# A four-stage decoder pipeline on one core: the next group's queries and scores placed behind the third coupling cycle, inner projections placed between attention steps

## The chip, the cores and the metric

The kernel runs on one core of a Trainium2 chip. Its engines are PE (TensorE, matrix products), DVE (VectorE), ACT (ScalarE), POOL (GpSimd) and SP (SyncE, which issues DMAs). Each works through a queue of its own, in a fixed order, and they meet only in semaphores. The metric is the device time of one execution in microseconds, lower is better; quoted is the median of several runs.

## What is computed

The reference is a decoder of two layers over 32 sequences of 256 tokens, width 256, with a context of 120 keys for each sequence:

```python
# layer 0
x = LN(x + random_feature_projection(x))       # exp(dot products - correction) times exp(...)
x = LN(x + cross_attention(x, ctx))            # 16 heads of 16, 120 keys
z = x
for _ in range(3):                             # the coupling cycles
    t = sigmoid(gelu_net(z))                   # 256-256-128-64-1
    z = z + (0.1 + range * (0.7 * global_net(mean(x)) + 0.3 * t - 0.5) * 2) * twist(z)
x = LN(x + z)
# layer 1
u, g = split(x @ W_in.T);  u = silu(conv4(u) + conv_b)
h = exp(-softplus(u) * exp(A_log)) * h + u * u     # scan over 256 tokens, 512 channels x 16 states
x = LN(x + (u * sum(h) * silu(g) + D * u) @ W_out.T)
x = LN(x + (gelu(x @ ctx.T) * (x @ ctx.T)) @ ctx)
e = argmax(router(x));  x = LN(x + p_e * (x @ E[e] + b[e]))   # 8 experts
```

It is cut and paraphrased here; for what follows the number and order of the operations matter. All is float32 but for a small split of the maxima into bf16 parts.

## The kernel before

The 32 sequences are 16 groups (G) of two (512 tokens). A group goes through four stages, each in another turn, so that a turn works on up to five groups at once, named by their role: `nxt` (random features, keys, values, first norm), `f` (front: attention, three coupling cycles, ln2, ln3), `m` (inner projections, convolution, 64 state scans), `b` (back: last chunk of the scans, ln4, gated context, ln5, router, places), and `e` (experts for rows sorted by expert). There are 19 turns: 0, 1, 2 fill the pipeline, a hardware loop runs turns 3 to 14, turns 15, 16 and 17 to 18 drain it. Behind them a tail handles what is left in the experts' regions, in five rounds (`ROUNDS`), with rows and weights fetched by SP (`fetch_tail`).

Each engine has its own `turn`: PE's `turn` (a list of calls), DVE's, ACT's and POOL's `turn_`. The order of the calls is written out by hand, and it alone sets what stands behind what. The scans are the thread through it. `PLAN` has 68 entries: 64 scans (4 chunks of 16 states) and 4 outputs. On DVE `states(m, b, n)` runs the plan of group m up to entry n (52 in a turn, `HALF + 2`), and `carried(b, n)` the rest of the group in front, at the start of the next turn. On ACT `decays(m, b, n)` makes the decay factors that the scans need, and at the steps in `SQUARE_AT` the squared input of a chunk (`xc2`, one bank, so the square of a chunk waits for the last scan of the chunk ahead). POOL adds each scan to a sum (`add_chunk`), adds `deltas` in between, multiplies with the gates, and issues the stores of rows (`scatter`, `store`). A coupling cycle (`cycle(f, s)`) is a chain of four layers, PE and ACT by turns, for two batches, and ends with `rotate` on DVE.

What stands where at the start of a turn: PE transposes ln1 of f and ln3 of m, and does `mamba_in` (eight inner projections of 128 x 512, by turns in banks 4 and 5), `queries` and `scores` of f, interleaved; ACT copies and, for the last four, applies SiLU; DVE takes the 16 `maxima` between carried scans and convolutions, and `copy_maxima` ends this part. Then come the 18 steps of `attend` (`weigh`: scores with the maxima subtracted, softmax on ACT, `mix`), with ln4, gated context, ln5, router and count of b in between, and then projection, ln2, the three cycles, and the sums of ln3 and ln1.

DVE's line 1263 is the scan, 1172 the maxima, 1213 to 1216 the rotation, 520 a norm's apply, 1269 the output entry of the plan. ACT's 1721 is a decay, 1715 the square, 1617 the softmax, 1669 the couple, 1676 and 1679 the reads of inner projections, 1568, 1682, 1732 and 1746 table loads. POOL's 1954 is the add, 1921 the delta, 1960 the product with the gates, 1929 and 1939 the indirect stores. PE's products all have line 698, transposes of norms 528.

## Time and profile before

| | |
|---|---|
| median of 3 runs | 3189.08 us (3188.79 to 3192.89) |
| profiled execution | 3201.66 us, span 3199.9 us |
| PE busy | 2376.1 us (74%) |
| DVE busy | 2385.3 us (75%) |
| ACT busy | 1814.6 us (57%) |
| POOL busy | 1620.4 us (51%) |
| mean granted TensorE clock | 0.773 of 2.4 GHz |

The profiled execution is one run, 0.4% above the median. Busy shares are means over the span; the bound has to be read from a single turn, from what each engine waits for. Idle time before an operation stands in square brackets in the timeline, with the operation that ended it.

### The profile page before, as it was taken

The numbers are of one execution on the slowest core, as the hardware profiler recorded it, in microseconds if no ns is written. First come the engines' busy times: TensorE is split into PE (matmuls) and PEld (weight loads), VectorE is DVE, ScalarE is ACT, GpSimd is POOL, SyncE is SP. The second block draws the span as 40 slices with busy tenths as digits, with TensorE's granted clock in tenths as the row PEclk, the third lists the DMA queues.
The fourth block names the chain that finished last, engine by engine and source line by source line (L and its number), as shares of the span: only waits on it lengthen the run. The fifth ranks groups of instructions, "written<-read, shape, count | busy, mean of one in ns | idle before, by whom it ended". The sixth has DMA issues, their size and how long they took to land.

```text
span 3199.9 us, 41158 instructions
## 1 busy us (share of the span) xinstructions
PE 2376.1 (74%) x10524; PEld 1485.5 (46%) x10524; DVE 2385.3 (75%) x4003; ACT 1814.6 (57%) x3254; POOL 1620.4 (51%) x1303
## 2 busy tenths in 40 slices
PE   6887787877777786777778787877868787775334
PEld 3545453544545353454545355454635445452223
DVE  2257778787868778786877879687787968788822
ACT  1556575665657475565656566565746646575411
POOL 1045555555555555554555565555555556456722
PEclk7768777787878787787878878687877878786557
DMA  3000000010100101010010101001010100001014
GB/s 108 17 1 17 7 30 21 17 42 13 48 6 10 45 16 47 13 50 6 16 41 16 47 13 50 6 24 39 10 47 15 48 6 30 17 1 46 30 37 147
DMA packets 45401, 95.94 MB, mean 30 GB/s; under 512 B 7773, under 2 KB 23327, under 8 KB 44960
## 3 DMA queue, kind: packets, MB, share of 16 engines
q1 hardware_dynamic: 38304, 77.27, 7.8%
q0 software_dynamic: 6912, 16.93, 1.4%
q14 instruction: 158, 1.29, 0.1%
q8 instruction: 27, 0.44, 0.1%
HBM read 76.72 MB, written 20.60 MB: 30 GB/s over the span
## 4 chain that ended last, share of the span: by engine, by line
DVE 33%; PE 29%; issue 17%; ACT 11%; POOL 5%; DVEq 2%; SPq 1%; ACTq 0%; DMA 0%; POOLq 0%
PE bank L698 25%; DVE h_ring L1263 13%; PE bank L528 4%; DVE x L520 3%; ACT a_ring L1721 3%; POOL ysum L1954 3%; DVE ln_stats L502 3%; DVE smax L1172 2%; DVE qT L1214 2%; DVE qT L1213 1%; ACT L1568 1%; DVE x45rows L1311 1%; DVE x45rows L520 1%; DVEq L1262 1%; ACT L1682 1%
## 5 line engine op out<-in xcount | busy, mean ns | idle before, releaser
L1954 POOL TENSOR_TENSOR ysum<-ysum,h_ring 128x512 f32<-128x512 f32 x896 | 1143.2, 1276 | 851.2 <-DVE h_ring L1263 797.9
L1263 DVE TENSOR_TENSOR_SCAN h_ring<-a_ring,bank 128x512 f32<-128x512 f32 x1024 | 1176.5, 1200 | 107.4 <-ACT bank L1715 86.8
L1721 ACT ACTIVATE a_ring<-soft,decay 128x510 f32<-128x510 f32 x1024 | 655.6, 711 | 19.9 <-POOL soft L1921 16.4
L698 PE MATMUL bank<-x3T,w_winT 128*128 128x512 f32 x512 | 343.1, 815 | 47.1 <-ACT res L1679 36.2
L698 PE MATMUL bank<-qT,kmask 32*120 32x256 f32 x1024 | 240.2, 563 | 33.3 <-ACT spare L1617 25.0
L1172 DVE TENSOR_REDUCE smax<-bank 128x4 f32<-128x480 f32 x256 | 155.1, 647 | 145.0 <-PE bank L698 145.0
L698 PE MATMUL bank<-spare,w_cn_w 128*128 128x256 f32 x768 | 213.3, 408 | 55.1 <-ACT spare L1650 42.8
L698 PE MATMUL bank<-kmask,qT 32*128 32x240 f32 x1024 | 161.6, 439 | 108.1 <-DVE smax L1172 107.3
L528 PE MATMUL bank<-w_ident,x 128*128 128x128 f32 x384 | 113.2, 439 | 171.6 <-DVE x L520 171.6
L1954 POOL TENSOR_TENSOR ysum<-h_ring 128x512 f32<-128x512 f32 x64 | 81.6, 1275 | 304.3 <-DVE h_ring L1263 304.2
L698 PE MATMUL bank<-x12T,w_cn_w 128*128 128x256 f32 x768 | 211.3, 432 | 18.0 <-ACT x12T L1601 15.2
L698 PEld LDWEIGHTS bank<-x3T,w_winT 128*128 128x128 f32 x512 | 124.4, 260 | 203.8 <-issue 139.2
L1617 ACT ACTIVATE spare<-bank 120x512 f32<-120x512 f32 x256 | 137.8, 590 | 126.5 <-PE bank L698 126.3
L1921 POOL TENSOR_TENSOR soft<-xc,soft 128x512 f32<-128x512 f32 x64 | 82.6, 1301 | 232.8 <-ACT soft L1696 232.8
L513 ACT ACTIVATE ln_logv<-ln_mv,eps 128x4 f32<-128x4 f32 x100 | 29.4, 294 | 295.4 <-DVE ln_mv L506 204.5
L698 PEld LDWEIGHTS bank<-kmask,qT 32*128 32x128 f32 x1024 | 99.2, 208 | 206.4 <-DVE smax L1172 141.1
L698 PEld LDWEIGHTS bank<-spare,w_cn_w 128*128 128x128 f32 x768 | 130.3, 193 | 125.5 <-ACT spare L1650 55.9
L698 PEld LDWEIGHTS bank<-x12T,w_cn_w 128*128 128x128 f32 x768 | 162.4, 217 | 53.7 <-ACT x12T L1601 21.4
L528 PEld LDWEIGHTS bank<-w_ident,x 128*128 128x128 f32 x384 | 70.0, 201 | 221.4 <-DVE x L520 207.9
L698 PEld LDWEIGHTS bank<-qT,kmask 32*120 32x120 f32 x1024 | 108.6, 256 | 107.5 <-ACT spare L1617 53.8
L1679 ACT ACTIVATE res<-bank 128x512 f32<-128x512 f32 x64 | 36.1, 588 | 194.0 <-PE bank L698 194.0
L1213 DVE TENSOR_TENSOR qT<-couple,x12T 128x256 f32<-128x256 f32 x96 | 55.7, 581 | 116.0 <-ACT couple L1669 116.0
(245 smaller groups left out, 4538.4 us busy)
## 6 DMA issues: line engine op xcount, KB each, us to landing
sorted_weights<-in_expert_w SPq DMA_DIRECT2D x64, 384.0 KB, 3.8
sorted_rows<-sorted_x SPq DMA_DIRECT2D x64, 130.0 KB, 2.5
x0T<-in_xT SPq DMA_DIRECT2D x16, 512.0 KB, 3.2
x<-in_x SPq DMA_DIRECT2D x16, 512.0 KB, 3.4
ctxT<-in_ctxT SPq DMA_DIRECT2D x16, 240.0 KB, 2.5
ctxTb<-in_ctxT SPq DMA_DIRECT2D x16, 240.0 KB, 2.6
ctxb<-in_ctx SPq DMA_DIRECT2D x16, 240.0 KB, 3.2
a_ring<-in_expert_w SPq DMA_DIRECT2D x8, 384.0 KB, 3.8
```

Source lines behind the costliest of these rows:

```text
L502: n.chain.then(v.bn_stats(n.stats[:, t, :], n.sum[:, t, :]))
L520: v.tensor_scalar(n.x[:, t, :], n.sum[:, t, :], n.mv[:, t, 0:1], n.rstd[:, t:t + 1], ALU.subtract, ALU.mult).then_inc(n.x_ready.sem, 1)
L528: last = pe.transpose(banks[c][:, t * P:(t + 1) * P], n.x[:, t, c * P:(c + 1) * P], ident[:, :])
L698: return pe.matmul(o, l, r, start=start, stop=stop)
L1172: v.tensor_reduce(smax[:, t, :].rearrange("p (e r h) -> p r e h", e=DC, r=4)[:, r, :, :], bank[u % 3][:, 0:480].rearrange("p (e h k) -> p ...
L1213: cyc_chain.then(v.tensor_tensor(out=turn[:, 0, b, :], in0=couple[:, b, :], in1=z1, op=ALU.mult))
L1214: cyc_chain.link(v.tensor_tensor(out=turn[:, 1, b, :], in0=couple[:, b, :], in1=z0, op=ALU.mult))
L1263: scanned.then(v.tensor_tensor_scan(h_ring[:, k % HRING, :], a_ring[:, SLOT[k], :, :].rearrange("p b s -> p (b s)"), xc2, 0.0, ALU.mult, A ...
L1617: a.activation(probs[:, s % 4, :, :].rearrange("p k s -> p (k s)"), bank[s % 3][0:KEYS, :], ACT.Exp, scale=1.0 / np.sqrt(DK)).then_inc(pro ...
L1721: a.activation(a_ring[:, SLOT[k], :, 1:S], delta[:, c, :].rearrange("p (b s) -> p b s", b=NB)[:, :, 1:S], ACT.Exp, scale=decay[:, k:k + 1] ...
L1921: p.tensor_tensor(out=delta[:, c, :], in0=xc[:, c, :], in1=soft[:, c, :], op=ALU.add)\
L1954: p.tensor_tensor(out=total, in0=first, in1=h_ring[:, (c * STATES + n) % HRING, :], op=ALU.add)\
```

## The change

All five engines get another order, in short:

- `nxt` does more in its turn: ln1's transposes, `queries` (PE's `front`), all 16 `scores` and the maxima now come at the end of the turn ahead of its attention, behind the third coupling cycle of f. `f` begins its turn with `attend` at once.
- The inner projections of m come between the steps of `attend`, one at a time, all in bank 2; attention's own score banks go from three to two. The gates are copied by ACT, and one SiLU over all four (`silu_gates`) follows later, with a semaphore `gates_ready` for POOL.
- b's ln4, gated context, ln5 and router come later among PE's calls; first projection, values and ln1 of nxt come between the first and the second cycle; the experts of e between the second and the third.
- `SQUARE_AT` goes from (6, 18, 36, 50) to (3, 17, 33, 49), `DELTA_AFTER` from {13, 18} to {22, 24}; the entries at which DVE and ACT switch between scans and other work are all set anew.
- Buffers: ln1 writes in x0 itself and transposes to x45T; `rotate` has a buffer of its own (`turned_by`); the kept copies of the fourth chunk lie in `feats`, so POOL's `norms` waits for the scans of b.
- Tail: the pads of the experts' regions are issued half by SP and half by ACT, without waiting for the last stores, and all tail weights by ACT, between its copies.

The diff, cut to its core (DVE's and ACT's turn, PE's turn, the tail):

```diff
-DELTA_AFTER = {13: 2, 18: 3}
+DELTA_AFTER = {22: 2, 24: 3}
-SQUARE_AT = (6, 18, 36, 50)
+SQUARE_AT = (3, 17, 33, 49)
...
-        IN = [bank[k][:, :] for k in (4, 5, 4, 5, 4, 5, 4, 5)]
+        IN = [bank[2][:, :] for k in range(2 * IC)]
...
@@ PE, turn @@
                 for k in range(SLOTS + 2):
                     if f is not None:
+                        if k == 3 and m is not None:
+                            pe.wait_ge(n3.xT_ready.sem, n3.xT_ready.at(m, DC))
                         attend(f, k, k + 1)
+                    if m is not None:
+                        if k == 0:
+                            norm_turn(pe, n3, m, TURN)
+                        elif k == 2:
+                            mamba_in(m, 0, 2)
+                        elif 3 <= k <= 8:
+                            mamba_in(m, k - 1, k)
...
                 if nxt is not None:
+                    if f is not None:
+                        pe.wait_ge(gate_ready.sem, gate_ready.at(f, CYC))
+                    if e is not None:
+                        pe.wait_ge(sorted0.psum_ready.sem, sorted0.psum_ready.at(e, 2))
+                    front(nxt)
                 if m is not None:
                     mamba_out(m, b, e, 0, 2)
                 if f is not None:
+                    if nxt is not None:
+                        pe.wait_ge(qT_ready.sem, qT_ready.at(nxt, DC))
                     rotate_back(f, 0)
+                    rotate_back(f, 1)
+                if nxt is not None:
+                    scores(nxt, 0, 8)
+                    turn_maxima(nxt)
@@ DVE, turn_, the order after the change from entry 24 on @@
+                states(m, b, 24)
+                    rotate(f, 0); rotate(f, 1)
+                    values(nxt)
+                    find_places(b)
+                states(m, b, 26)
+                    plan_turn(b)
+                    ln1_sum(nxt)
+                states(m, b, 30)
+                    norm_apply(v, n1, nxt)
                 states(m, b, 33)
+                    rotate(f, 2); rotate(f, 3)
+                states(m, b, 37)
+                    sorted_add(sorted0, e, MB)
                 states(m, b, 41)
+                    norm_apply(v, n6, e)
+                    rotate(f, 4); rotate(f, 5)
+                states(m, b, 45)
+                    ln3_sum(f)
+                    maxima(nxt, 0, 2)
+                    norm_apply(v, n3, f)
+                    maxima(nxt, 2, 4)
+                states(m, b, 48)
+                    maxima(nxt, 4, 6)
                 states(m, b, HALF)
+                    maxima(nxt, 6, 8)
+                    negate_maxima(nxt)
                 states(m, b, HALF + 2)
+                    copy_maxima(nxt)
@@ ACT, turn_, the order after the change from decay 17 on @@
+                decays(m, b, 17)
+                    route(b)
+                decays(m, b, 27)
+                    cycle(f, 0); nat()
+                    keys(nxt)
+                decays(m, b, 33)
+                    norm_rstd(a, n1, nxt)
+                decays(m, b, 37)
+                    cycle(f, NB)
+                    sorted_copy(sorted0, e, MB); nat()
+                decays(m, b, 47)
+                    norm_rstd(a, n6, e)
+                    cycle(f, 2 * NB)
+                    norm_copy(a, n1, nxt, TURN1); queries(nxt); nat()
+                    norm_rstd(a, n3, f)
+                decays(m, b, 56)
@@ ACT, tail @@
+            a.wait_ge(plan_ready.sem, plan_ready.at(G - 1, 1))
+            pad(a, 1)
+            a.wait_ge(sorted0.psum_ready.sem, sorted0.psum_ready.at(G - 2, 2))
+            for r, (k, q) in enumerate(tail_sets[0:2]):
+                fetch_weights(a, k, tail_index, r * NT)
             for r, (k, q) in enumerate(tail_sets[0:2]):
                 sorted_copy(k, q, TAIL_TURN[r])
+                fetch_weights(a, tail_sets[r + 2][0], tail_index, (r + 2) * NT)
```

At the start of a turn DVE has `carried(b, HALF + 9)`, `convolve(m, b, 0)`, `carried(b, HALF + 12)`, `convolve(m, b, 2)`, `carried(b, len(PLAN))`, then `normalize_context(f, 0)`; ACT has softmax steps in pairs, each with one read of an inner projection between, `silu_conv` of chunks 0 and 1 behind softmax step 5, and `silu_conv` of chunks 2 and 3 with `silu_gates` behind step 9.

## Rows read from the trace of the kernel before

**Rows 1.** Stretches of a turn: start:end, length, busy us (count) PE PEld DVE ACT POOL, clock.

```profile
2344.60:2394.80 50.20, 38.83 (x134) 18.86 (x133) 37.85 (x53) 26.93 (x41) 21.89 (x17) 0.81 0.17 53
2394.80:2438.50 43.70, 37.43 (x224) 23.23 (x224) 29.64 (x51) 24.05 (x44) 26.99 (x21) 0.66 0.04 12
2438.50:2528.90 90.40, 67.98 (x296) 47.66 (x292) 80.48 (x141) 61.48 (x119) 51.21 (x42) 0.84 0.06 21
```

**Rows 2.** Waits of DVE in this turn: us in total, times, longest us.

```profile
DVE smax L1172 <- PE bank L698: 8.5, 4, 5.3
...
DVE qT L1213 <- ACT couple L1669: 5.0, 1, 5.0
...
DVE ug L1316 <- ACT ug L1734: 3.9, 1, 3.9
```

**Rows 3.** Timeline of DVE: start, us, line, operation, count, [idle before <-releaser].

```profile
2460.16 8.99 DVE L1263 TENSOR_TENSOR_SCAN h_ring<-a_ring,bank 128x512 f32<-128x512 f32 x8
2474.10 0.42 DVE L1213 TENSOR_TENSOR qT<-couple,x12T 128x256 f32<-128x256 f32 x1 [4.95 <-ACT couple L1669]
...
2522.35 1.46 DVE L520 TENSOR_SCALAR x<-x,ln_mv,ln_rstd 128x256 f32<-128x256 f32 x4
...
2525.97 3.02 DVE L520 TENSOR_SCALAR x<-spare,ln_mv,ln_rstd 128x256 f32<-128x256 f32 x4
```

**Rows 4.** Rotations alone (tile x12T on DVE), one stretch a cycle: length, busy us, clock.

```profile
2473.90:2477.20 3.30, 2.95 (x8) 1.00 0.00 0
2492.40:2496.70 4.30, 4.20 (x8) 1.00 0.01 2
2512.60:2518.60 6.00, 5.83 (x8) 0.60 0.04 16
```

**Rows 5.** Timeline of PE, same columns.

```profile
2346.74 5.29 PE L698 MATMUL bank<-x3T,w_winT 128*128 128x512 f32 x8 [0.68 <-ACT x3T L534]
2351.87 3.60 PE L698 MATMUL bank<-x12T,w_wq 128*128 128x512 f32 x8
2355.30 1.88 PE L698 MATMUL bank<-x3T,w_winT 128*128 128x512 f32 x4
...
2386.08 1.97 PE L698 MATMUL bank<-kmask,qT 32*128 32x240 f32 x8 [2.27 <-DVE smax L1172]
...
2506.51 3.62 PE L698 MATMUL bank<-w_woutT,xpad 128*128 128x256 f32 x16
```

**Rows 6.** Stretches with attention, columns as in rows 1: turn 0 alone, and mid-turn.

```profile
67.00:101.00 34.00, 33.21 (x220) 16.54 (x224) 0.75 (x2) 9.91 (x18) 0.00 (x0) 0.51 0.00 1
2412.00:2424.00 12.00, 7.92 (x82) 4.51 (x81) 9.52 (x17) 7.82 (x14) 9.03 (x8) 1.00 0.15 41
```

**Rows 7.** Timeline of POOL: the first deltas, and eight adds in a row.

```profile
2368.88 2.62 POOL L1921 TENSOR_TENSOR soft<-xc,soft 128x512 f32<-128x512 f32 x2 [5.28 <-ACT soft L1696]
...
2461.54 10.69 POOL L1954 TENSOR_TENSOR ysum<-ysum,h_ring 128x512 f32<-128x512 f32 x8 [2.09 <-DVE h_ring L1263]
```

**Rows 8.** Timeline of ACT: table loads ahead of two cycles, nine decays, the first couple.

```profile
2466.18 1.28 ACT L1746 ACT_TABLE_LOAD   x1
...
2479.61 5.60 ACT L1721 ACTIVATE a_ring<-soft,decay 128x510 f32<-128x510 f32 x9
2485.23 1.28 ACT L1746 ACT_TABLE_LOAD   x1
...
2491.73 0.60 ACT L1669 ACTIVATE couple<-couple,base,gate_scale 128x256 f32<-128x256 f32 x1
```

**Rows 9.** The tail: SP's pads and last fetches, PE's last products, POOL's last stores.

```profile
3108.86 9.76 SPq L630 DMA_DIRECT2D sorted_x<-sorted_x  x8
...
3163.12 1.44 SPq L610 DMA_DIRECT2D xpad<-sorted_x  x2
...
3180.46 0.59 PE L698 MATMUL bank<-x0T,ones_rows 128*128 128x256 f32 x2
...
3193.93 0.97 POOL L1939 DMA_INDIRECT out<-xpad  x1 [0.30 <-issue]
```

More of the change, by code:

```diff
@@ L334, in program @@
         x12T, x3T, x45T = (sb(n, [P, DC, T]) for n in ("x12T", "x3T", "x45T"))
-        n1, n2, n3 = Norm("ln1", x12, x12T, x0), Norm("ln2", x12, x12T), Norm("ln3", x3, x3T, sum3)
+        n1, n2, n3 = Norm("ln1", x0, x45T), Norm("ln2", x12, x12T), Norm("ln3", x3, x3T, sum3)
         n4, n5, n6 = Norm("ln4", x45, x45T), Norm("ln5", x45, x45T), Norm("ln6", x6, None)
-        x1b = x12
+        x1b = x0
         class Sorted:
@@ L556, in program, with fetch_weights, pad @@
         out_rows = out.rearrange("g p t d -> (g p t) d")
+        def fetch_weights(eng, k, index_, j0):
+            for j in range(NT):
+                e = eng.value_load(index_[0:1, 1, j0 + j:j0 + j + 1], min_val=0, max_val=(EXPERTS - 1) * P)
+                eng.dma_start(k.weights[j], ins["expert_w"][bass.ds(e, P), :]).then_inc(k.weights_ready.sem, 16)
+        def pad(eng, half):
+            for e in range(half, EXPERTS, 2):
+                row_ = eng.value_load(tail_fill[0:1, e:e + 1], min_val=0, max_val=NOWHERE - P)
+                eng.dma_start(sorted_x[bass.ds(row_, P), :], sorted_x[NOWHERE:NOWHERE + P, :])\
+                    .then_inc(padded.sem, 16)
         block = ctx.enter_context(nc.Block())
@@ L979, in cycle, with front @@
                             glob(f, 3)
+            def front(g):
+                norm_turn(pe, n1, g, TURN1)
+                queries(g)
             def turn(f, m, b, nxt, e):
-                if m is not None:
-                    rotate_back(m, 1)
-                if f is not None:
-                    norm_turn(pe, n1, f, TURN1)
-                if m is not None:
-                    norm_turn(pe, n3, m, TURN)
-                    mamba_in(m, 0, 2)
-                if f is not None:
-                    queries(f)
@@ L1037, in turn @@
-                    if k == 2 and m is not None:
-                        pe.wait_ge(in_read.sem, in_read.at(m, 2 * IC))
                 if nxt is not None:
@@ L1044, in turn @@
                     rfs(nxt, 1, f)
+                if b is not None:
+                    norm_turn(pe, n5, b, MB)
                 if f is not None:
                     norm_turn(pe, n2, f, TURN)
+                if b is not None:
+                    router(b)
+                if f is not None:
                     layer(f, 1, 0)
@@ L1053, in turn @@
                     cycle(f, 0)
+                if b is not None:
+                    count(b)
+                if nxt is not None:
+                    keys(nxt, f)
+                    values(nxt, f)
+                    first_project(nxt)
+                if f is not None:
+                    cycle(f, NB)
                 if e is not None:
@@ L1081, in _ @@
             first_project(0)
+            front(0)
+            scores(0, 0, 8)
+            turn_maxima(0)
             turn(0, None, None, 1, None)
@@ L1547, in _ @@
             norm_apply(v, n1, 0)
+            maxima(0, 0, 8)
+            negate_maxima(0)
+            copy_maxima(0)
             turn_(0, None, None, 1, None)
@@ L1757, in turn_, with attention @@
             def turn_(f, m, b, nxt, e):
-                if f is not None:
-                    norm_copy(a, n1, f, TURN1)
+                def attention(s0, s1):
+                    if f is not None:
+                        softmax(f, m, s0, s1)
                 if m is not None:
                     norm_copy(a, n3, m, TURN)
+                attention(0, 2)
                 if m is not None:
-                    mamba_in(m, 0, 2)
-                decays(b, None, 60)
-                if f is not None:
-                    queries(f)
+                    mamba_in(m, 0, 1)
+                decays(b, None, 59)
                 if m is not None:
-                    mamba_in(m, 2, IC)
+                    mamba_in(m, 1, 2)
+                attention(2, 4)
+                if m is not None:
+                    mamba_in(m, 2, 3)
+                decays(b, None, 62)
+                if m is not None:
+                    mamba_in(m, 3, 4)
                 decays(b, None, STEPS)
                 decays_done[0] = 0
+                attention(4, 6)
                 if m is not None:
+                    mamba_in(m, 4, 5)
                     silu()
@@ L1795, in turn_ @@
                     nat()
-                if f is not None:
-                    softmax(f, b, 4, 6)
-                decays(m, b, 14)
-                if f is not None:
-                    softmax(f, b, 6, 8)
+                decays(m, b, 12)
                 if b is not None:
```

298 lines of the change are left out of this document (118 added, 180 removed).

## Prediction

> **What bounds the kernel now.** I began with the page's first part: no engine is busy for all of the span, so no engine's total is the bound; what counts is how the queues wait for each other. The turns of the middle repeat each other, so one can stand for twelve. I took the one from 2344.6 to 2528.9 us, 184.3 us, which begins where VectorE goes on with the fourth chunk of scans of the group in front, and cut it at VectorE's own landmarks: the first stretch ends with the product that closes this chunk (2394.8), the second where the square for chunk 1 (k = 16 on) lands (2438.5). The table of stretches [rows 1] gives VectorE 37.85 + 29.64 + 80.48 = 148.0 us of work, and idle time (length less busy) of 12.4, 14.1 and 9.9 us, 36.3 together. VectorE's queue is fixed by hand and holds something of every stage, so a turn is its busy time plus each wait that an earlier queue position forces on it. PE has about as much work, 144.2 us, but part of that is work at the lower clock: the granted clock is 0.81, 0.66 and 0.84 in the stretches.
>
> The waits of VectorE [rows 2] name what is late: maxima waiting for scores, 8.5 us; the first rotation of a coupling cycle waiting for ScalarE, 5.0; the gated product, 3.9. A scan takes 1.12 us (eight in 8.99), a single rotation operation 0.42 alone [rows 3]; the eight of a cycle take 2.95 us where POOL has run out of adds, 4.20 and 5.83 in the two later cycles, where POOL runs [rows 4].
>
> **The change, part by part.** No arithmetic is added or dropped. The rotation gets its own buffer, ln1 its own output, the four SiLUs of the gates become four copies and one SiLU of 2048 columns (some 2 us of ScalarE, where it is not last). What is new is the order, so I walk one new turn, with VectorE's clock at 0 when the copy of the transposed maxima is done.
>
> *First stretch.* The 16 maxima with their preparation, 10.3 us of VectorE, and the waits for them leave it. In their place PE and ScalarE do pairs of score and mixing steps, with one of the eight inner projections between them, all through the single bank 2, so each projection waits for ScalarE's copy of the one before it. A projection is 1.88 us at the high clock and 5.29/2 less overlap, some 3.5, for the first ones of a turn at the low [rows 5]; a pair of attention steps is 33.2/8 = 4.15 us at the low clock [rows 6], half at the high. At the high clock PE's copies 0 and 1 reach VectorE at 10.7 (it has been free since 7.9: 2.8 idle), and ScalarE gets to the softplus of chunks 0 and 1 at 26. That is near the present 24.3 us (2368.88 against 2344.6) [rows 7]. Behind it, in POOL's queue, stand both deltas (2.6), six adds at 1.34 (eight in 10.69) and the product with the gates (1.3): 38. VectorE has its last scan at 29.5 and waits 8.4 for that. Then comes an output step, a normalization and a wait of 1.1 for the square, which ScalarE reaches by its own way at 40.4 (ten softmax steps, two projections and the new SiLU ahead of it). The stretch is 40.4 instead of 50.2, with 12.8 of idle time: the maxima's work is gone from here, the idle time is not.
>
> *Second stretch.* Here VectorE now also has one normalization and ln2's sum and apply, 6.1 us, from the third. Idle time: 1.5 for ln4 (its product starts only when mixing step 8 has let it), 4.1 for the gated product (PE must do transposes, a score pair and the product first: as now, 3.9 [rows 2]), 1.4 in the sums of ln5 and ln2, 2.8 for the router, which now stands behind two sets of transposes. 29.6 + 6.1 + 9.8 = 45.5 us [rows 1].
>
> *Third stretch.* From the square for chunk 1, at 85.9, ScalarE has ten decays at 0.62 (nine in 5.60), 6.2, and then the first coupling cycle, 7.9 from its table load at 2466.18 to the rotation at 2474.10; VectorE has seven scans, an output step and the expert's weight, 9.6: the rotation waits 4.6 [rows 3, 8]. **The second rotation waits 10.2 us**, and this is the largest term. VectorE is to scan all of chunk 1 and go straight to it. ScalarE has the square of chunk 2 (k = 33) ahead of that cycle, the square waits for the last scan of chunk 1, and only behind it come 4 decays (2.5) and the cycle from its table load to the first couple, 7.1 (2485.23 to 2492.33): 0.6 + 2.5 + 7.1 [rows 8]. No other work is queued on VectorE in between. Now this place has no wait. The third rotation waits 0.5. ln3's sum stands behind PE's transposes of ln1 (1.1), two copies (1.2), the queries (3.6), the residual and output projection (1.9 + 3.6) and rotate_back (1.1); VectorE has a rotation and four scans for this, and waits 4.7 [rows 5]. Of the eight score pairs behind it, four find other work between them, the other four cost 0.8 each at the high clock: 3.1. With 0.3 for the values and small gaps of 0.6 the idle time is 24.0, against 9.9.
>
> *Busy time.* All three cycles' rotations now come when POOL has drained its adds (it is starved by the waits): 3 x 2.95 = 8.9 instead of 13.0, -4.1 [rows 4]. The apply of ln3 likewise: 1.46, as the apply at 2522.35 takes without POOL's adds, instead of 3.02 at 2525.97 [rows 3], -1.5; ln1's comes under POOL's adds, +0.8. So 148.0 - 4.8 = 143.2. The Trainium skill's "SBUF — State Buffer", section "Who interferes with whom", says that a vector instruction with two SBUF inputs and a GpSimd one that reads SBUF lock each other out for a whole instruction. The stretched rotations fit it: by that rule the gain is kept in each cycle that meets no add, while taking the mean of the three cycles as a fixed price would give turns 4.1 us longer, 3289 us in all.
>
> The turn is 143.2 + 12.8 + 9.8 + 24.0 = 189.8; walking it event by event, with the queue handovers, I get 190.2, and take that: **+5.9 us**. By stretch it is 40.4 + 45.5 + 104.3. There are 13 turns with all this (numbers 2 to 14): +77.
>
> *The other turns.* Turn 0 gets the scores of group 1 at its end and turn 1 loses them at its start; both are exposed; 0, +-10. Turn 15 has no next group: -5. Turns 16 and 17 have no attention: 0, +-5.
>
> *The end.* SP now issues 8 pads and 40 fetches one after another, from 3108.86 to 3164.6 [rows 9]: 1.3 us for a pad, 1.1 for a fetch, 55.7 in all, and PE's last products, from 3180.46, wait for this. With ScalarE taking half of the pads and all weights, SP has 4 pads, their landing and 20 rows: some 30 us. It also no longer waits for the stores first (2 us). PE would end some 25 us earlier, if ScalarE issues at SP's 1.1 (it does not issue any now: this is the nearest row) and the fetches between its copies delay nothing. What is late next is POOL's 20 stores at 0.97 + 0.30, the last at 3193.93, which would end some 28 us earlier. I take -25 (bounds -15 and -29).
>
> Sum: +77 - 5 - 25 = +47. The profiled execution took 3201.7 us (span 3199.9), 0.4% over the median of 3189.1, so I add the difference to the median: **3236 us**.
>
> **Unknown costs.** The clock is what no row of before can fix, since this mix of work isn't there. Attention alone runs at 0.51 for 34 us (67 to 101), though PE is busy for 33.2 of them; attention between full-size products ran at 1.00 (2412 to 2424) [rows 6]. My sum has the first stretch at the high clock, the middle with the rows at the low, and the scores at the high. Middle at the high: gated and ln4 chains and router some 5.5 shorter. Scores at the low (a pair at 1.97, as at 2386.08 [rows 5], instead of about half): four exposed pairs, +4. First stretch at the low: its PE work is 51 us instead of 27, and some 8 to 12 of that show. So a turn has 184.7 and about 204 as its ends. I take the middle since the known rows lie on both sides.
>
> **Rivals.**
> 1. *The clock stays high* because full-size projections now stand between the attention steps. For it: 2412 to 2424 at 1.00, and the present first stretch at 0.81. Against: 0.51 in pure attention, and the scores now come in one block at the turn's end. Then the turn is 184.7 or, if the handovers are a little shorter than I walked them, 182: 13 x (+0.4 to -2.3) - 30 gives 3130 to 3165. It decides from a turn of 186.4 on (13 x 2.1 = 30 less than my sum has). 0.33, together with slips of my walk in that direction; **3160**.
> 2. *The clock is low in the first stretch.* A ping-pong through one bank leaves PE idle after each projection, and the low clock makes each step of it longer. 13 x 17 - 30 and 13 x 11 - 30: 3300 to 3380; **3345**. For it: projections at some 3.5 us now, whenever scores held PE up before them [rows 5]. Against: PE would be busy in 27 of 40 us with full-size products. 0.15.
> 3. *The large stall is hidden.* If the second coupling cycle didn't stand behind the square, 4 to 5 us a turn less. The queues as written exclude this; no chance of its own.
> The forecast itself (3190 to 3320): 0.47. Within 0.2% (some 6 us, about what can be told from no change here): 0.05.
>
> Range: the clock's ends give 3150 to 3390; 1 in 10 left out above, 1 in 10 below: 3120 to 3350. Faster 0.33, same 0.05, slower 0.62.
>
> **What would show it.** Turns of 190 us. VectorE waiting 10 us for the couple once per turn, and 4 to 5 once more, in 13 turns; some 15 for the couple together instead of 5.0. Maxima waits shrunk from 8.5 to 3 or 4, but a wait of some 8 us for POOL's last product of the fourth chunk. Rotations of 3.0 all three times. Granted clock of the first 40 us of a turn: above 0.8 my sum or rival 1, at 0.6 rival 2. Last PE product some 25 us nearer to the last scan. I am wrong if the couple waits are small, or if the middle, now 0.66, comes out near 1.

## Result and profile after the change

The changed kernel takes **3535.93 us** (3534.35 to 3536.22, 4 runs) against 3190.98 us for the kernel before on the same chip: a ratio of 1.1075, 95% interval 1.1055 to 1.1095. It is 345 us slower. The forecast was 3236 us, and 3120 to 3350 was to hold the time: the direction was right, the size wrong by 300 us, and the time lies outside the range.

Both engines that carry the work are as busy as before, in a longer span. First part of the page of the changed kernel:

```profile
PE 2377.9 (67%) x10524; PEld 1517.8 (43%) x10524; DVE 2359.0 (67%) x4003; ACT 1839.4 (52%) x3268; POOL 1626.6 (46%) x1303
```

VectorE has 26 us less work than before and 360 us more idle time. To find where, I cut both profiled executions at one landmark, ScalarE's copy that keeps the fourth chunk's input at the end of each turn (one a turn; its start times subtracted):

| part | before | after | difference | predicted |
|---|---|---|---|---|
| start to the copy of turn 1 | 313.6 | 377.3 | +63.6 | 0 +- 10 |
| 13 turns, 2 to 14 | 2393.6 | 2679.8 | +286.1 (22.0 each) | +77 (5.9 each) |
| turn 15 | 181.1 | 181.8 | +0.7 | -5 |
| turn 16 | 132.7 | 139.2 | +6.5 | 0 (with 17) |
| behind the last copy | 178.8 | 155.9 | -22.9 | -25 |
| span | 3199.9 | 3533.9 | +334.0 | +47 |

A turn is 206.1 us on average: 201.8 for the first of the thirteen, then 207.5 and 205.5 by turns. Here is one of the shorter kind, from 2441.2 to 2646.8, from the copy of the maxima to the next, cut where the squares for chunks 0 and 1 land. The line behind it is the middle stretch of the turn before, of the longer kind. Then come, of that turn before too, the idle time ahead of the second cycle's layers, the first 5 us of those layers in two lines, and the score block at the turn's end (the columns are those of rows 1):

```profile
2441.22:2485.70 44.48, 35.51 (x192) 17.38 (x196) 29.67 (x33) 30.80 (x48) 27.46 (x23) 0.81 0.19 64
2485.70:2531.50 45.80, 36.66 (x186) 23.39 (x178) 36.29 (x64) 25.18 (x53) 25.95 (x20) 0.80 0.10 34
2531.50:2646.81 115.31, 70.98 (x281) 50.22 (x279) 81.33 (x147) 58.18 (x106) 47.16 (x39) 0.74 0.02 6
...
2277.80:2325.92 48.12, 38.85 (x184) 25.39 (x175) 35.49 (x64) 25.54 (x53) 25.96 (x20) 0.75 0.10 32
...
2360.00:2376.50 16.50, 3.45 (x8) 2.83 (x9) 7.74 (x9) 6.40 (x11) 8.48 (x7) 0.50 0.00 0
2373.00:2376.00 3.00, 2.95 (x7) 2.42 (x8) 0.00 (x0) 1.20 (x3) 0.00 (x0) 0.50 0.00 0
2376.00:2378.00 2.00, 2.00 (x6) 1.28 (x5) 0.00 (x0) 0.75 (x2) 0.00 (x0) 0.50 0.00 0
2415.00:2441.20 26.20, 14.40 (x60) 8.61 (x60) 19.93 (x32) 7.66 (x14) 11.00 (x10) 0.51 0.04 14
```

Predicted were 40.4 + 45.5 + 104.3. So the first stretch is 4 us longer than walked and the third 11. The middle came out as walked in this turn, and 2.6 us longer in the turns of the other kind. The waits of VectorE in this turn name the pieces (rows 2 have those of before):

```profile
DVE turned_by L1208 <- ACT couple L1664: 22.2, 3, 12.4
DVE ysum L1264 <- POOL ysum L1975: 8.0, 1, 8.0
DVE smax L1167 <- PE bank L700: 6.2, 5, 1.5
DVE soft L1234 <- ACT xpad L1671: 4.6, 1, 4.6
DVE spare L495 <- PE bank L884: 4.2, 1, 4.2
DVE ug L1311 <- ACT ug L1733: 3.6, 1, 3.6
```

The couple now costs 22.2 us in three waits instead of 5.0 in one. The longest is the predicted one. ScalarE's timeline of the turn before shows it (there it is 12.5 us): the square waits 10.2 us for VectorE's last scan of chunk 1, and only behind it come the decays, the table load and the cycle. TensorE had nothing to do for 18.9 us. Its next layers took 6.58 us, and up to 2378.0 the granted clock was 0.50, the lower of its two levels:

```profile
2367.77 0.60 ACT L1714 ACTIVATE bank<-xc 128x512 f32<-128x512 f32 x1 [10.19 <-DVE h_ring L1258]
2368.31 2.54 ACT L1720 ACTIVATE a_ring<-soft,decay 128x510 f32<-128x510 f32 x4
2370.86 1.28 ACT L1745 ACT_TABLE_LOAD   x1
...
2379.57 0.60 ACT L1664 ACTIVATE couple<-couple,base,gate_scale 128x256 f32<-128x256 f32 x1
```

```profile
2373.05 6.58 PE L700 MATMUL bank<-spare,w_cn_w 128*128 128x256 f32 x16 [18.90 <-ACT spare L1645]
...
2415.64 1.97 PE L700 MATMUL bank<-kmask,qT 32*128 32x240 f32 x8 [2.32 <-DVE smax L1167]
2418.36 1.97 PE L700 MATMUL bank<-kmask,qT 32*128 32x240 f32 x8 [0.74 <-DVE smax L1167]
```

The last two lines are score pairs: 1.97 us each, 2.71 apart (2418.36 less 2415.64), at a granted clock of 0.51. VectorE waits 1.49 us at four of them and 0.20 at a fifth, 6.2 in all (the line of the maxima above).

### The profile page after: what moved, and what is told of

Its sections match the earlier page's. It is cut to its first block, busy times and chain, and to the rows that moved or that the text cites. A ratio compares the mean times of both kernels' runs of the same rounds, so it can differ in the third digit from the quotient of the medians.

```text
span 3533.9 us, 41095 instructions
## 1 busy us (share of the span) xinstructions
PE 2377.9 (67%) x10524; PEld 1517.8 (43%) x10524; DVE 2359.0 (67%) x4003; ACT 1839.4 (52%) x3268; POOL 1626.6 (46%) x1303
## 4 chain that ended last, share of the span: by engine, by line
PE 38%; DVE 24%; issue 16%; ACT 13%; POOL 5%; DVEq 1%; ACTq 1%; DMA 0%; SPq 0%; POOLq 0%
PE bank L700 35%; DVE h_ring L1258 9%; ACT a_ring L1720 5%; POOL ysum L1967 3%; PE bank L528 2%; DVE ln_stats L502 2%; DVE smax L1167 2%; DVE x L520 2%; ACT L1745 2%; DVE x45rows L1306 1%; ACT couple L1659 1%; ACT spare L1645 1%; DVE x45rows L520 1%; ACT L1563 1%; DVE ln_mv L506 1%
## 5 line engine op out<-in xcount | busy, mean ns | idle before, releaser
L700 PE MATMUL bank<-spare,w_cn_w 128*128 128x256 f32 x768 | 296.9, 545 | 322.9 <-ACT spare L1645 321.2
L700 PEld LDWEIGHTS bank<-spare,w_cn_w 128*128 128x128 f32 x768 | 186.6, 269 | 416.2 <-ACT spare L1645 334.2
L700 PE MATMUL bank<-kmask,qT 32*128 32x240 f32 x1024 | 236.0, 606 | 141.1 <-DVE smax L1167 140.2
L700 PE MATMUL bank<-x3T,w_winT 128*128 128x512 f32 x512 | 281.6, 676 | 29.6 <-ACT xpad L1671 12.8
L1208 DVE TENSOR_TENSOR turned_by<-couple,x12T 128x256 f32<-128x256 f32 x96 | 40.5, 422 | 362.4 <-ACT couple L1664 362.4
L1714 ACT ACTIVATE bank<-xc 128x512 f32<-128x512 f32 x64 | 38.4, 600 | 424.8 <-DVE h_ring L1258 424.6
L700 PEld LDWEIGHTS bank<-kmask,qT 32*128 32x128 f32 x1024 | 142.1, 300 | 227.7 <-DVE smax L1167 209.7
L700 PEld LDWEIGHTS bank<-x3T,w_winT 128*128 128x128 f32 x512 | 95.7, 208 | 166.5 <-issue 97.9
L700 PE MATMUL bank<-spare,vals 120*32 120x256 f32 x1024 | 95.8, 452 | 78.6 <-DVE qT L1190 78.6
L1236 DVE SCALAR_TENSOR_TENSOR soft<-xpad,w_columns,soft 128x512 f32<-128x512 f32 x192 | 137.9, 784 | 0.0
```

The costliest lines, as they stand in the source:

```text
L700: return pe.matmul(o, l, r, start=start, stop=stop)
L1236: step = v.scalar_tensor_tensor(out=o, in0=x, scalar=w, in1=o, op0=ALU.mult, op1=ALU.add)
```

## Experiments

Two questions: is the order of the queues worth what the walk said, and is the rest the low clock? "A turn" below is the mean of turns 2 to 14 of the profiled execution between the kept copies; before 184.1, changed 206.1. Ratios are to the kernel before on the same chip.

**The order.** The second cycle ahead of the square, on ScalarE:

```diff
                 decays(m, b, 33)
                 if nxt is not None:
                     norm_rstd(a, n1, nxt)
-                decays(m, b, 37)
                 if f is not None:
                     cycle(f, NB)
```

> The changed kernel, but on ScalarE the second coupling cycle stands ahead of the decays 33 to 37 and so ahead of the square for chunk 2 (k = 33), which waits for VectorE's last scan of chunk 1. Nothing else is touched. Theory 1 (the order makes the stall): in the trace of the changed kernel ScalarE is free at 2357.6, behind ln1's reciprocal root; 8 to 9 us of cycle from there end at about 2366.5, and VectorE comes to the rotation at 2367.7. The wait of 12.5 us shrinks to under 2, some 1 us of it comes back as a wait of the next scan for the square, and up to 3 us because POOL no longer runs dry and slows the rotations. A turn gives back 8 to 11 us; thirteen turns and two at the ends: 3380 to 3425 us. Theory 2 (another chain is late at the same place, and the wait moves on): the turn gives back under 4 us, over 3480 us, and the waits of VectorE show a new one of 8 us or more behind the rotation.

Measured: 3372.3 us, ratio 1.058 (1.056 to 1.060), a turn 195.6. The turn is as the first theory had it, the time 8 us below its range. This one line of order is 164 us, 10.5 of the 22 us a turn; the rest of the 164 lies in the turns at both ends. The wait of 12.5 us is gone; the first cycle's is 6.7 and the third's 3.2. What came back is a slower rotation, since GpSimd has adds to do there again. VectorE's waits in a turn of this kernel, then VectorE's and GpSimd's timelines:

```profile
DVE turned_by L1208 <- ACT couple L1664: 9.8, 2, 6.7
```

```profile
2453.98 0.92 DVE L1208 TENSOR_TENSOR turned_by<-couple,x12T 128x256 f32<-128x256 f32 x1
2454.82 1.49 DVE L1209 TENSOR_TENSOR turned_by<-couple,x12T 128x256 f32<-128x256 f32 x1
2456.34 1.38 DVE L1210 TENSOR_TENSOR x12T<-x12T,turned_by 128x256 f32<-128x256 f32 x1
2457.64 0.41 DVE L1211 TENSOR_TENSOR x12T<-x12T,turned_by 128x256 f32<-128x256 f32 x1
```

```profile
2452.00 4.02 POOL L1966 TENSOR_TENSOR ysum<-ysum,h_ring 128x512 f32<-128x512 f32 x3 [2.09 <-DVE h_ring L1258]
2456.10 1.34 POOL L1974 TENSOR_TENSOR ysum<-ysum,res 128x512 f32<-128x512 f32 x1
```

As long as GpSimd runs, up to 2457.4, an operation of the rotation takes 0.9 to 1.5 us, and 0.41 from then on: 5.5 us for the eight instead of 2.95. The Trainium skill ("SBUF — State Buffer", "Who interferes with whom") says that a VectorE instruction with two inputs in SBUF contends with a GpSimd instruction that reads SBUF, and that the ports they share are an exclusive lock. This trace agrees: 0.9 to 1.5 us beside GpSimd, 0.41 without it. The theory of the order stands.

**The place of one operation on VectorE**, `normalize_context(f, 0)` ahead of the wait for GpSimd's product:

```diff
-                carried(b, len(PLAN))
+                carried(b, len(PLAN) - 1)
                 if f is not None:
                     normalize_context(f, 0)
+                carried(b, len(PLAN))
```

> The changed kernel, but on VectorE the normalization of the first half of the context stands ahead of the wait for GpSimd's product instead of behind it. In the trace VectorE is idle from 2475.7 to 2483.7 with this 0.7 us of work queued behind the wait, its operand is there at 2479.3, and TensorE waits 5.5 us for it. Theory 1 (a queue position alone makes this wait of TensorE): TensorE goes on at 2480.1, ln4's and the gated product's waits (0.8 + 0.9 and 3.6) shrink by half, and the turn by 1.5 to 3 us: 3490 to 3515 us. Theory 2 (TensorE is not late in the middle): only the 0.7 us of VectorE's own work or nothing, 3525 to 3536 us.

3498.7 us, ratio 1.096 (1.093 to 1.099), a turn 203.4: 2.7 less, in the range of the first theory. The wait of 8.0 us is now cut in two, 3.7 for the normalization's operand and 3.6 for the product, with the 0.7 us of work between them:

```profile
DVE qT L1190 <- ACT couple L1621: 3.7, 1, 3.7
DVE ysum L1264 <- POOL ysum L1976: 3.6, 1, 3.6
```

The next kernel comes from the other side and halves GpSimd's last adds:

```diff
-                    p.tensor_tensor(out=total, in0=first, in1=h_ring[:, (c * STATES + n) % HRING, :], op=ALU.add)\
+                    w = S if c == CARRIED and n > DELTAS_AT else T
+                    p.tensor_tensor(out=total[:, 0:w], in0=first[:, 0:w],
+                                    in1=h_ring[:, (c * STATES + n) % HRING, 0:w], op=ALU.add)\
```

> The changed kernel, but of the fourth chunk's adds on GpSimd those behind the deltas (n = 10 to 15) add only 256 of the 512 columns; this leaves part of the sum over the states out. It shortens the chain to the product with the gates, for which VectorE waits 8.0 us in each turn. Theory 1 (this wait sets the end of the first stretch, as the prediction had it, with ScalarE's square only 1.1 us behind): GpSimd is some 3.5 us earlier, but the square ends at 2485.7 as now, so the first stretch keeps its length, and what is gained is that TensorE's mixing step and fourth output projection begin 3 us earlier for ln4 and the gated product: 1 to 2.5 us a turn, 3495 to 3520 us. Theory 2 (GpSimd alone is late there): the full 3.5 us a turn, 3480 us or less. Theory 3 (nothing behind it waits for TensorE either): within 3 us of 3535.

3493.2 us, ratio 1.094 (1.091 to 1.098), a turn 203.4. VectorE's waits in a turn of this kernel:

```profile
DVE ysum L1264 <- POOL ysum L1977: 4.7, 1, 4.7
...
DVE h_ring L1258 <- ACT bank L1714: 4.1, 1, 4.1
```

GpSimd is 3.3 us earlier, and 3.2 of it are waited for at the square instead (0.9 before): two chains end there side by side, as predicted. What is gained, 2.7 us a turn, is then not VectorE's own wait. It is as much as in the kernel above, where TensorE alone was let go earlier, and slightly more than the 1 to 2.5 expected (3493.2 lies 2 us below that range).

Both moves at once:

> The changed kernel with both moves at once: on ScalarE the second coupling cycle ahead of the decays 33 to 37 and the square, on VectorE the normalization ahead of the wait for GpSimd. Alone they made a turn of the middle 195.6 and 203.4 us, out of 206.1. Theory 1 (they lie in different stretches, each ends at a landmark of its own, so they add up): 206.1 - 10.5 - 2.7 = 192.9 us a turn, 3325 to 3345 us, and 8 to 9 us a turn over the kernel before remain, which are those of the low clock and of the scores. Theory 2 (the time won in one is waited for in the other): 195 us a turn, 3365 us or more.

3351.1 us, ratio 1.049 (1.048 to 1.051), a turn 194.0. Between the two theories: of the 2.7 us, 1.5 are left. The two cycle waits that remain grew from 9.8 to 11.0 us in a turn.

**The clock.** TensorE gets products that nobody reads, where it stands idle:

```diff
+            def fill(n):
+                for k in range(n):
+                    mm(bank[5][:, :], winT[:, 0, 0:P], n3.xT[:, 0, :], True, True)
...
                 for n in range(1, 5):
+                    if n == 2:
+                        fill(n2_fill)
                     for k in (s, s + 1):
```

> The changed kernel with idle products added: 28 matrix products of 128x512, whose result nobody reads, on TensorE between the first and the second layer of the second coupling cycle, where it stands idle for 18.9 us, and 4 at the same place of the third cycle. At the high clock one takes 0.45 us, so that 28 are 12.6 us and fit into the idle time. Theory 1 (the stalls are longer than predicted because TensorE comes to the layers at the low clock): the layers of the second cycle, 6.6 us for 16 products in the trace, take some 4, the rotation's wait falls from 12.5 to about 10.2, that of the third cycle from 2.6 to under 1.5: 2.5 to 4 us a turn, 3480 to 3500 us. Theory 2 (the clock is not what makes them long; the handovers between the engines are): no change or, as the extra products get in the way, slower, 3530 to 3560 us.

3566.9 us, ratio 1.119 (1.117 to 1.121), a turn 207.9. Slower, above the ranges of both theories, because I had sized the filling wrongly. TensorE's timeline:

```profile
2373.03 24.20 PE L700 MATMUL bank<-x3T,w_winT 128*128 128x512 f32 x56
2397.06 4.42 PE L700 MATMUL bank<-spare,w_cn_w 128*128 128x256 f32 x16
```

One product of 128x512 is two records, 0.865 us together, not 0.45, so the filling ran over by 4 to 5 us. But behind it the layers took 4.42 us instead of 6.58. With a filling that fits:

> As the kernel with 28 and 4 idle products in the second and third coupling cycle, but 20 and 3. One product of 128x512 turned out to take 0.865 us (56 records in 24.2 us), not 0.45, so 28 ended 4.3 us after ScalarE had the first layer ready; 20 take 17.3 us and fit into the 18.9 idle ones. Theory 1 (the clock lengthens the cycle's steps): the layers of the cycle took 4.42 us instead of 6.58 at the high clock, and from the second layer to the couple 3.2 instead of 4.4; the wait of the second rotation goes from 12.5 to 10.5 to 11, of the third from 2.6 to about 1.5: 2 to 3 us a turn, 3490 to 3505 us. Theory 2 (the handovers lengthen them, and the clock is nothing): 3530 to 3540 us.

3487.2 us, ratio 1.093 (1.090 to 1.096), a turn 202.9: the first theory, 3 us below its range. More work on TensorE, 49 us less time. VectorE's waits for the second and third couple:

```profile
2346.38 0.42 DVE L1214 TENSOR_TENSOR turned_by<-couple,x12T 128x256 f32<-128x256 f32 x1 [10.26 <-ACT couple L1670]
2364.98 0.42 DVE L1214 TENSOR_TENSOR turned_by<-couple,x12T 128x256 f32<-128x256 f32 x1 [1.24 <-ACT couple L1670]
```

10.3 and 1.2 instead of 12.5 and 2.6; the prediction, with the layers at the high clock, had 10.2 and 0.5. The first cycle, with three products more behind its first layer (in bank 4):

> The kernel with 20 and 3 idle products in the second and third cycle, and 3 more (2.6 us) in the first one, behind its first layer, where TensorE stands idle for 3.1 us. Theory 1 (the first cycle too is 2.6 us longer than predicted because of the low clock): its second to fourth layers at the high clock, the rotation's wait 5 instead of 7.2 us, 2 to 3 us a turn less than with the two fills (203.1), 3450 to 3465 us. Theory 2 (the first cycle waits for ScalarE's decays and its table load, and the clock adds nothing): within 5 us of 3487, or slower.

3473.9 us (3464.4 to 3486.1, wider than the others), ratio 1.089 (1.086 to 1.092), in neither theory's range. The profiled execution is the fastest of the four, 3464.4 us: there a turn is 201.4, and the first couple's wait goes from 7.2 to 5.9. That is 1.3 of the 2.6 us in question; the other half is not explained by this. The gain in time over the kernel with two fillings is not shown, as the intervals of the two ratios overlap.

On top of both moves, with 5 and 6 products:

> As the kernel with both moves, and 5 idle products of 128x512 (4.3 us) between the first and second layer of the second cycle and 6 (5.2 us) in the third, where TensorE stands idle for 5.5 and 6.2 us in the trace of the kernel with the cycle moved. Theory 1 (the rest of the cycles' waits is the low clock): the third cycle's wait goes from 3.2 to about 1.5, and the second cycle, on which nothing waits any more, gives nothing: 1.5 to 2.5 us a turn under the kernel with both moves, 3300 to 3325 us. Theory 2 (with the large idle time gone the clock is high enough, or the second cycle's fill pushes back the experts behind it): within 5 us of that kernel, or slower.

3355.3 us, ratio 1.050 (1.049 to 1.052), a turn 194.0: the second theory. The couple waits shrink by 1.2 us, and VectorE's first wait for an inner projection grows from 4.7 to 6.3. With the large gap gone, filling brings nothing.

**The score block.** The same filling behind each pair, two products and then one:

```diff
+                    if u >= 2:
+                        fill(filled)
```

> The changed kernel with two such idle products of 128x512 behind each score pair but the first, while TensorE would wait for VectorE's maxima. Theory 1 (the scores at the turn's end cost what they do because their own mix of short products and waits holds the clock down): granted clock of this stretch over 0.8 instead of 0.51, a pair takes 1.0 us instead of 1.97, the distance of two pairs falls from 2.71 to 2.0 us, and the first 11 us of the next turn run at the high clock too. 4 to 7 us a turn, 3430 to 3480 us, although TensorE does 14 products more. Theory 2 (the clock does not follow from what TensorE does here): it stays at 0.51, each pair then takes 1.97 + 1.8, the distance is 3.8 or more, and a turn is 5 to 8 us longer, 3610 to 3650 us.

> The changed kernel with one idle product of 128x512 behind each score pair but the first (two of them raised the clock of the stretch from 0.51 to 0.87 and cut a pair from 1.97 to 1.08 us, but took 1.98 us themselves where VectorE left 0.74, so that the distance of two pairs grew from 2.71 to 2.92). One takes 1.0 us. Theory 1 (the score block is long because of the low clock, which this mix of short products and waits keeps down): a pair 1.08 + 1.0 = 2.1 to 2.2 us apart, 0.5 less for each of six to seven: 3 to 4 us a turn, 3470 to 3500 us. Theory 2 (half as much filling does not hold the clock up): 0.5, the pairs then lie 1.97 + 1.9 apart, and the turn is 5 us or more longer: over 3600 us.

3604.8 us (ratio 1.131, 1.129 to 1.133) with two, 3648.1 us (1.144, 1.140 to 1.147) with one; a turn 211.3 and 214.2. The block in the table of stretches, first with two, then with one:

```profile
2466.00:2492.00 26.00, 24.13 (x88) 11.08 (x88) 18.07 (x29) 7.02 (x12) 9.98 (x9) 0.87 0.02 8
```

```profile
2493.00:2519.00 26.00, 26.00 (x70) 11.29 (x66) 15.17 (x24) 6.08 (x12) 9.54 (x8) 0.50 0.02 6
```

Two raised the clock and cut a pair from 1.97 to 1.08 us, as the first theory had it, but they took 1.98 us where VectorE left 0.74, so the time is far above that theory's range. One left the clock where it was and cost its full price at the low level, 2.08 us: the second theory. Neither separates clock from handover, since both change the length of the block. So instead the products were shortened until a pair at the low clock, 1.21 us in the trace, is about as long as a whole one at the high (this leaves half of the scores out):

```diff
-                                      kmask[r * 32:(r + 1) * 32, t // 2, e, :, :], True, True)
+                                      kmask[r * 32:(r + 1) * 32, t // 2, e, :, 0:60], True, True)
```

> The changed kernel, but the score products that feed the maxima take 120 instead of 240 columns (the maxima are taken over half of the keys, each read twice, so VectorE's work keeps its size). It leaves half of these scores out and makes a pair at the low clock about as long, 1.0 us, as a whole pair is at the high one (1.08). In the trace of the changed kernel a pair takes 1.97 us, VectorE waits 1.49 us at each of five maxima and has 7.65 us of gaps in the block; in the first, fast pairs of turn 0 it waited 0.60. Theory 1 (the low clock makes the block that much longer than predicted): waits of 0.6, 4 to 5 us less a turn, 3465 to 3485 us. Theory 2 (the handovers between the two engines make it long): under 2 us a turn, 3505 us or more.

3478.1 us, ratio 1.088 (1.085 to 1.091), a turn 202.7, 3.4 less. The time is in the range of the first theory, the gain a turn a little under its 4 to 5 us. TensorE's pair and VectorE's maxima in this kernel:

```profile
2375.93 1.21 PE L700 MATMUL bank<-kmask,qT 32*128 32x120 f32 x8 [0.74 <-DVE smax L1167]
```

```profile
2386.01 1.22 DVE L1167 TENSOR_REDUCE smax<-bank 128x4 f32<-128x480 f32 x2 [0.73 <-PE bank L700]
...
2391.32 1.22 DVE L1167 TENSOR_REDUCE smax<-bank 128x4 f32<-128x480 f32 x2 [0.73 <-PE bank L700]
```

The gaps are 0.73 at four pairs, 2.9 us in the block instead of 6.2; my walk had 3.1. (The 7.65 us in the expectation count one wait of 1.49 too many; with 6.2 the 3.3 us of gaps that are gone are the 3.4 us of the turn.) With both moves in addition:

> The kernel with both moves (cycle and normalization, 194.0 us a turn), with the same half scores. Theory 1 (the gaps of the score block add to the rest whatever stands elsewhere): 189 to 190 us a turn, 3280 to 3300 us; what then separates a turn from the 184.1 of before are the cycles' waits. Theory 2 (in that kernel POOL or ScalarE is late behind the block, so the gaps are hidden): over 3330 us.

3295.9 us, ratio 1.031 (1.028 to 1.033), a turn 190.6, 3.4 less than with the moves alone, as above. The score block adds to the rest wherever the rest stands. What is left over the 184.1 of before is not in the cycles' waits alone, as I had expected: in this turn they are 10.2 us against 5.0, and the first inner projection is waited for 5.9 us against 1.3.

**Parts of the change in the kernel before.** The tail alone:

> The kernel before with the edits of the tail alone: pads issued half by SyncE and half by ScalarE, all tail weights by ScalarE, rows by SyncE, no wait for the last stores ahead of the pads. Theory 1 (the tail's part of the change is worth by itself what was predicted): the stretch behind the last kept copy was 178.8 us before and is 155.4 in the changed kernel, so 20 to 26 us less here as well: 3165 to 3171 us, a version faster than both. Theory 2 (it pays only where ScalarE comes early to the tail): the weights that ScalarE issues between its copies delay the first rounds, and no more than 10 us are left: 3180 us or more.

3175.3 us, ratio 0.996 (0.995 to 0.997): faster than both. Behind the last kept copy 159.0 us are left of 178.8, 19.8 less, a little under the 20 to 26 expected. The median of the whole moved by 14 only and missed the expected 3165 to 3171. The 19.8 compares two single executions, and those of one kernel differ by 12 us here (3169.7 to 3181.7) and by 15 in the kernel before.

The lesson of the first experiment in the kernel before, alone and with the tail:

```diff
-SQUARE_AT = (6, 18, 36, 50)
+SQUARE_AT = (6, 18, 32, 50)
...
-                decays(m, b, 36)
+                decays(m, b, 32)
                 if f is not None:
                     cycle(f, 0)
...
+                decays(m, b, 34)
                 if nxt is not None:
                     keys(nxt)
-                decays(m, b, 45)
+                decays(m, b, 40)
```

> The same order of ScalarE in the kernel before, with the tail left as it was, so that the two parts can be told apart. Theory 1: 16 to 20 us over the kernel with both, 3140 to 3160 us. Theory 2 (the order gives nothing): 3180 to 3190 us.

> The kernel before with the new tail and the lesson of the first experiment used on it: on ScalarE the first coupling cycle stands behind decay 32 instead of 36, the square for chunk 2 right behind the cycle (at 32 instead of 36) and ahead of the keys, and the second cycle behind decay 40 instead of 45. In the trace before, the first rotation waits 5.0 us for the couple and the scan behind it 2.8 us for the square. Theory 1 (what stands ahead of a couple on ScalarE is what VectorE waits for): TensorE's first layer, which ends at 2466.2, lets the cycle come only 1.2 us earlier, and the square comes 3.1 us earlier: 2.5 to 4 us a turn in thirteen or fourteen turns, 3120 to 3145 us with the tail. Theory 2 (GpSimd's adds or the decays moved behind the cycle are late instead): under 1 us a turn, 3160 us or more.

3186.2 us (ratio 0.998, 0.997 to 0.9985) and 3168.2 us (0.992, 0.990 to 0.994). A turn is 183.9 in both, against 184.1 before and 183.8 with the tail alone, so the order gives nothing in the turns that can be told from none: the second theory. The first couple's wait, 5.0 before, is 4.7 in one turn and 6.1 in the next. The waits for a square go from 5.9 to 3.1, those for decays from 0.9 to 2.4. ScalarE's queue doesn't pace that cycle. In this kernel ScalarE is through with its decays and its table load at 2455.8 and then waits twice for TensorE's first layer; before, it had no such wait:

```profile
2457.07 0.84 ACT L1650 ACTIVATE spare<-bank,w_columns 128x256 f32<-128x256 f32 x2 [1.23 <-PE bank L698]
...
2459.24 0.84 ACT L1650 ACTIVATE spare<-bank,w_columns 128x256 f32<-128x256 f32 x2 [1.18 <-PE bank L698]
```

The last kernel is the fastest found; the part of the change in it is the tail.

## Why the prediction was right in direction and wrong in size

*The second rotation behind the square* (10.2 us): right. It is 12.5 in the trace, 10.3 with the clock up, and undoing it gives back 10.5.

*Rotations of 3.0 all three times*: right, 2.95 each in the trace of the changed kernel. VectorE's busy time in a turn was put at 143.2 and is 147.3; 2.1 of the difference lie in the first stretch.

*The wait of 8.4 us for POOL's product, with the square 1.1 behind*: right, 8.0 and 0.9; the kernel with half adds shows both. That nothing hangs on it but VectorE was tacitly taken: the normalization queued behind it held TensorE up for 5.5 us, and this place is worth 2.7 us a turn (1.5 once the cycle is moved as well).

*The clock*: the step that failed. I gave two ends for a turn, 184.7 and 204, and took a value between them, with **the cycles and the scores at the high clock**. The score block runs at the low one (0.51), and so do the second cycle's layers for their first 5 us (0.50). The term for the three couple waits was 15.3 us and is 22.2. The fitted filling took 3.6 us of waits off that, a turn got 3.2 shorter, and filling the first cycle took off 1.3 more; 2 us are not explained. The term for the gaps of the scores was 3.1 and is 6.2; with the products halved they were 2.9. Together the two terms are 10.0 us a turn too small, 130 us in thirteen. The low case for the scores stood among the unknown costs, at +4 (3.1 in the trace). The cycles' clock did not: I priced their layers from the cycles of before, although I had just computed that the queue would leave TensorE idle for a long time ahead of them. The idle time of the same forecast should have changed the price of what stands behind it.

*The whole.* The spans differ by 287 us more than the +47 of the sum. Of these, 130 are the two terms above, some 53 lie in the first stretch, some 26 in the middle and the rest of the third, 64 in turns 0 and 1, and 14 behind turn 14. The forecast missed by 300: the other 13 are there because the profiled execution before was that much over the median to which I had added the sum.

*The first stretch* (40.4): 44.5, a third term that was too small. 1.8 us of it are VectorE's wait for the first inner projection, 4.6 instead of 2.8, with the first 11 us of the stretch at 0.50, and 2.1 are longer operations (in the turns of the other kind the wait is 6.2 and the operations 0.3). Not tested by a run of its own. *The middle* (45.5): 45.8 and 48.1 by turns. Its rows were taken at the low clock, 0.66, and it ran at 0.80 and 0.75, so part of this agreement may be luck; no run tests it.

*Turns 0 and 1* (0 +- 10): +63.6, the second step that failed. I moved one score block from turn 1 to turn 0 and forgot that turn 1 gets the block of group 2 at its own end. VectorE's first scan, in the kernel before and in the changed one:

```profile
205.12 14.55 DVE L1263 TENSOR_TENSOR_SCAN h_ring<-a_ring,bank 128x512 f32<-128x512 f32 x13 [1.69 <-ACT bank L1715]
```

```profile
203.17 0.88 DVE L1234 TENSOR_SCALAR soft<-xpad,w_columns 128x512 f32<-128x512 f32 x2 [15.63 <-ACT xpad L1671]
...
232.22 11.22 DVE L1258 TENSOR_TENSOR_SCAN h_ring<-a_ring,bank 128x512 f32<-128x512 f32 x10 [5.67 <-ACT bank L1714]
```

It comes 27 us later: the projections of turn 1, which ran beside the scores, now stand one by one between attention steps, and no group in front has scans to fill the time. From that scan to the kept copy it is 108.5 us before and 145.1 after, 37 more. Of these, the score block takes 23.6 us up to the copy (353.7 to 377.3, with scans between the maxima), and the couple waits are 24.7 instead of 11.0. These come from the two traces; no run took them apart.

*The tail* (-25): -22.9, of which the kernel before gets 19.8 from the new tail alone. SyncE's issues, its first and last in the timeline, take 29.3 us from 3462.45 to 3491.72 (predicted 30):

```profile
3462.45 4.61 SPq L566 DMA_DIRECT2D sorted_x<-sorted_x  x4
...
3490.27 1.45 SPq L616 DMA_DIRECT2D xpad<-sorted_x  x2
```

*The rivals.* The clock that stays high (0.33) was the most expensive error of judgement: its evidence was attention between full-size products, while the scores and cycles that decide stand elsewhere. The low clock (0.15) was right in kind, but placed in the first stretch, which is at 0.81; even its upper end of 3380 us held neither the cycles nor turns 0 and 1. The clock of the cycles had no bound at all, and turns 0 and 1 had one of 10 us where 64 came. The range was also added up wrongly: its own upper end of 204 us a turn gives 13 x 19.7 - 30 = +226, 3415 us, not 3390. That too would have been 120 us short. In rival 1, a turn of 186.4 us lies 13 x 3.8 = 49 us under my sum, not 30; the 13 x 2.1 there is what such a turn adds to the time before.

## What to carry to other kernels

In a schedule written by hand, look at what stands ahead of each releasing operation on its own engine: here an operation that waits for VectorE, queued ahead of a chain that VectorE waits for, cost 10.5 us a turn. Look in the trace for the wait first: in the kernel before, where ScalarE did not wait for VectorE in front of the cycle, putting four decays behind the cycle gave nothing. When a walk gives an engine a long idle time, price the work behind it at TensorE's low clock too. And walk the first turns of a pipeline separately, because what is hidden in a full turn is exposed there.

## What the runs showed of the hardware beyond that

In these traces TensorE's granted clock can't be read from its busy share. Scores with one idle product between them kept it busy for 26.00 of 26 us at 0.50; with two, for 24.13 of 26 us at 0.87. A score pair takes 1.97 us at the low level and 1.08 at the high, so part of a busy share is itself the clock's work. And products that nobody reads made this kernel 49 us faster where they fitted into idle time (3535.9 to 3487.2), 31 us slower where they overran it by a few us. Once the order was mended and the large idle time gone, they brought nothing (3351.1 without, 3355.3 with).
